# A graph kernel's start: the scan of all x behind two pairs with a power of their own

## The chip, the cores and the metric

The kernel runs on one core of a Trainium2 chip, written in Bass: every engine has an instruction list of its own, in the order in which the code calls its functions, and the lists meet only at semaphores. The metric is device time of one execution in microseconds, the median of the runs. Engines in the profile: PE (TensorE), PEld (its weight loads), DVE (VectorE), ACT (ScalarE), POOL (GpSimd) and SP (SyncE, which issues the DMAs here).

## The reference

For each of 32 graphs of 256 nodes with 64 features, hidden width 192:

```python
mask = (adj > 0.0).astype(x.dtype)
W1a, W1b = (W1[:F], W1[F:])
xj_proj = x @ W1a
diff = x[:, :, None, :] - x[:, None, :, :]
h = jax.nn.relu(xj_proj[:, :, None, :] + diff @ W1b + b1)
hm = jnp.einsum('bjkh,bjk->bjh', h, mask)
deg = jnp.sum(mask, axis=-1)
x = _layernorm(x + hm @ W2 + deg[..., None] * b2, axis=-1)
```

Node j's term for neighbour k splits into u[j] (from x[j], W1a + W1b and b1) and v[k] (from x[k] and -W1b). So hm[j] is the sum over j's few neighbours of relu(u[j] + v[k]).

## The kernel before, in words

Graphs go in 16 pairs; a pair is four tiles of 128 nodes. For each pair:

- DVE compares the adjacency with zero (masks, L1583), counts per row (count_masks, L1591), and sorts the nodes by count: sort_key (L1627), PE's prefix sums (keys, L1155), ranks (L1636) and permutation (L1650).
- PE turns the masks and sorts their columns (turn_masks, L1171), ACT copies them (copy_maskT, L821), and PE numbers each row's neighbours (number_slots, L1188), which ACT copies as slotT (copy_slots, L828). DVE compares slotT with each slot number: select pieces 0 to 10 (L1759, L1762, L1771, L1776) give 0/1 matrices `hot`.
- PE sorts x (sort_x, L1201; excess_tail, L1209), ACT copies xs (L836), and PE makes u: hidden_u_main (L1236) and hidden_u_tail (L1244), copied by ACT with the bias (L845, L855). hidden_v (L1257) makes v, which ACT copies twice: high_v to float16 (vh, L863) and full_v to float32 (vf, L870). POOL subtracts (low_v, L661): v = vh + vl. "main" is the first 128 hidden columns, "tail" the other 64 of both graphs.
- For each unit (a group of slot pieces; main has units 0 to 6, tail 0 to 3, the last of both being joint), ACT seeds a PSUM bank with u (seed, L900 and L903; seed_joint, L914), PE adds the selected v with matmuls against `hot` (gather, L1327), and DVE adds the relu of the bank to `sums` (add, L1796; L1810 for the joint unit after ACT's clamp_small, L939). Main unit 0 goes over ACT (take_out, L932) and POOL (add_taken, L715). A bank is seeded again when its addition is done; there are two.
- PE projects `sums` with W2 (project, L1290) and undoes the sort (unsort_y, L1304). DVE adds the residual and takes statistics (L1832, L1842); POOL, ACT and DVE normalize, and SP stores.

So that vh holds v well, u and v are scaled by a power of two from a bound on v. Pair 0 has a power of its own, from the maximum of its x (first_max, L1689, then first_scales). All later pairs share one, from the maximum of all x: ACT sums |x| over four quarters of 512 KB (sum_chunk, L815), DVE takes the largest (most, L1685), PE spreads it over the partitions (spread_x, L1132), and DVE and POOL scale the weights (scales, L1720; scale_inputs, L693). The bank of `x_tops` is ring buffer 1, which set_banks(1) must mark ahead of the gathers.

The order of the work is written out by hand on each engine: a prologue, `body(pair)` for the pairs of the loop by `run`, and an epilogue for pairs 14 and 15. In `body`, `old` is the pair before, `new` and `second` the next two. On PE keep_busy issues matmuls of a constant that nobody reads.

```python
def spread_x():
    eng.wait_ge(x_most_ready, 1)
    eng.wait_ge(ident32_ready, 1)
    eng.wait_ge(bound_ready[0], 1)
    eng.matmul(x_tops, x_most[:, 0:1].to_broadcast([P, P]), ident32[:, :], start=True,
               stop=True).then_inc(x_sums_ready[1], 1)
```

## Time and profile before

| | |
|---|---|
| time, median of 3 runs | 252.78 us (252.77 to 252.83) |
| the profiled execution: its span, first to last instruction | 250.9 us |
| PE busy | 235.9 us (94%) |
| DVE busy | 226.6 us (90%) |
| ACT busy | 209.8 us (84%) |
| POOL busy | 121.4 us (48%) |
| mean granted TensorE clock | 0.977 |

The profile comes from one execution; a busy share is an average over the start, the loop and the end, which have different limits. The clock of TensorE is given as a share of 2.4 GHz; its lower level, 1.2 GHz, shows as 0.50. "Idle before" in a row is the time for which the engine stood still ahead of the instruction, with the instruction that ended it.

### The profile page before, as it was taken

Reading aid. Unit: us, or ns where it says so; the run is one execution under the profiler, and the core shown is the slowest. Engines: PE = TensorE matmul, PEld = TensorE weight load, DVE = VectorE, ACT = ScalarE, POOL = GpSimd, SP = SyncE. Lnnn points to the kernel's source line nnn. Section 1 sums busy time; section 2 is a strip of 40 time slices with the busy share of each in tenths; the row PEclk is TensorE's granted clock in tenths of the full one; section 3 lists DMA queues with packets and bytes.
Section 4 is the critical chain, followed back from the end, with each engine's and each line's share of the span. In section 5 each row is a group of like instructions: output and inputs, shape, how many; then the busy total and the mean of one; then the engine's idle time right before and its main releaser. Section 6 shows DMA issues by size and latency. Waiting matters only on the chain. (4 is left out here: it accounts for less than half of the span.)

```text
span 250.9 us, 9244 instructions
## 1 busy us (share of the span) xinstructions
PE 235.9 (94%) x2810; PEld 188.7 (75%) x2813; DVE 226.6 (90%) x778; ACT 209.8 (84%) x572; POOL 121.4 (48%) x288
## 2 busy tenths in 40 slices
PE   7947989999999999999999999999999999998992
PEld 2524758888787878787888878887878888886761
DVE  4757699999999999999999999999999999997763
ACT  2384888989998989899899999898999989987631
POOL 1124444363645637463736364563736483576225
PEclk9985899999999999999999999999999999999998
DMA  6983003221212213131313021221310110000002
GB/s 201 357 325 106 3 4 123 70 84 30 70 54 78 73 55 96 44 107 42 106 39 107 14 74 59 64 82 47 105 44 25 43 46 0 25 24 1 3 8 63
DMA packets 10550, 18.20 MB, mean 73 GB/s; under 512 B 1296, under 2 KB 7696, under 8 KB 10512
## 3 DMA queue, kind: packets, MB, share of 16 engines
q1 hardware_dynamic: 10512, 17.73, 21.7%
q8 instruction: 19, 0.31, 0.5%
q14 instruction: 19, 0.16, 0.2%
HBM read 15.63 MB, written 2.10 MB: 71 GB/s over the span
## 5 line engine op out<-in xcount | busy, mean ns | idle before, releaser
L1327 PE MATMUL ring<-hot,vh 128*128 128x128 bf16 (+9 forms) x768 | 117.4, 255 | 1.3 <-ACT ring L914 1.0
L1327 PE MATMUL ring<-hot,vl 128*128 128x128 bf16 (+9 forms) x768 | 116.3, 251 | 0.0
L1796 DVE SCALAR_TENSOR_TENSOR sums<-ring,sums 128x256 f32<-128x256 f32 (+10 forms) x240 | 97.8, 428 | 4.3 <-PE ring L1327 1.9
L1327 PEld LDWEIGHTS ring<-hot,vh 128*128 128x128 f16 (+1 forms) x768 | 62.0, 104 | 23.6 <-issue 16.8
L1327 PEld LDWEIGHTS ring<-hot,vl 128*128 128x128 f16 (+1 forms) x768 | 61.9, 103 | 2.4
L661 POOL TENSOR_TENSOR vl<-vf,vh 128x384 f16<-128x384 f32 x32 | 29.7, 929 | 63.2 <-ACT vf L870 59.4
L903 ACT COPY ring<-u_sb 128x192 f32<-128x192 f32 (+8 forms) x160 | 49.3, 359 | 7.4 <-DVE sums L1796 7.4
L900 ACT COPY ring<-u_sb 128x512 f32<-128x512 f32 (+1 forms) x80 | 43.3, 559 | 0.4 <-issue 0.2
L715 POOL TENSOR_TENSOR sums<-taken,sums 128x512 f32<-128x512 f32 x16 | 20.7, 1292 | 27.1 <-ACT taken L932 27.1
L821 ACT CAST maskT<-bx 128x512 bf16<-128x512 f32 x32 | 18.5, 586 | 14.3 <-PE bx L1171 13.8
L1771 DVE TENSOR_SCALAR hot<-slotT 128x944 bf16<-128x944 f16 (+6 forms) x112 | 28.6, 280 | 0.0
L1591 DVE TENSOR_REDUCE counts<-mask 128x8 f32<-128x1024 bf16 x16 | 19.4, 1214 | 0.1
L828 ACT CAST slotT<-bx 128x512 f16<-128x512 f32 x32 | 18.9, 592 | 0.0
L1290 PEld LDWEIGHTS bx<-w2ms,sums 128*128 128x128 f32 x128 | 17.9, 192 | 1.3 <-DVE sums L1824 0.6
L1304 PE MATMUL bx<-y_sb,permT 128*128 128x64 f32 x128 | 18.6, 272 | 0.0
L1290 PE MATMUL bx<-w2ms,sums 128*128 128x64 f32 x128 | 17.9, 263 | 0.4 <-DVE sums L1824 0.4
L863 ACT CAST vh<-bx 128x384 f16<-128x384 f32 x32 | 15.4, 482 | 3.2 <-PE bx L1257 3.2
L1304 PEld LDWEIGHTS bx<-y_sb,permT 128*128 128x128 f32 x128 | 16.6, 191 | 0.9 <-ACT y_sb L884 0.5
L1188 PE MATMUL bx<-maskT,cst_half 128*128 128x128 bf16 x128 | 16.1, 221 | 0.1
L1583 DVE TENSOR_SCALAR mask<-adj_sb 128x1024 bf16<-128x1024 f32 x16 | 11.0, 688 | 5.4 <-DMA adj_sb<-adj 5.4
L1257 PE MATMUL bx<-w1vs,xT_sb 64*128 64x192 f32 x128 | 15.5, 362 | 0.3 <-ACT u_sb L855 0.3
L870 ACT COPY vf<-bx 128x384 f32<-128x384 f32 x32 | 15.5, 489 | 0.0
(119 smaller groups left out, 463.7 us busy)
## 6 DMA issues: line engine op xcount, KB each, us to landing
adj_sb<-adj SPq DMA_DIRECT2D x16, 512.0 KB, 3.7
x_sb<-x_pairs SPq DMA_DIRECT2D x16, 128.0 KB, 2.3
xT_sb<-xT SPq DMA_DIRECT2D x16, 128.0 KB, 2.1
x_all<-x SPq DMA_DIRECT2D x4, 512.0 KB, 7.9
out<-o_sb SPq DMA_DIRECT2D x16, 128.0 KB, 1.7
wts<-weights SPq DMA_DIRECT2D x1, 417.0 KB, 4.8
cst_general<-general SPq DMA_DIRECT2D x1, 256.0 KB, 3.2
cst_half<-half SPq DMA_DIRECT2D x1, 137.0 KB, 3.1
```

The source lines that it names most:

```text
L661: eng.tensor_tensor(vl[pair.side][:, c, :], vf[:, c, :], vh[pair.side][:, c, :], ALU.subtract).then_inc(vl_ready, 1)
L715: eng.tensor_tensor(to, taken[piece][:, :, :], to, ALU.add).then_inc(taken_added, 1)
L821: eng.copy(maskT[:, g * NT:g * NT + NT, :].rearrange("p t r -> p (t r)"), (bx1, bx2)[g][:, :]).then_inc(maskT_copied, 1)
L828: eng.copy(slotT[:, g * NT:g * NT + NT, :].rearrange("p t r -> p (t r)"), (bx0, bx1)[g][:, :]).then_inc(slots_copied, 1)
L900: last = eng.copy(to, u.unsqueeze(1).broadcast_to([P, sum(map(whole, pieces)), n, P]))
L903: last = eng.copy(view(pair, part, unit, piece), u[:, :, 0:PIECES[piece][2]])
L1290: eng.matmul(to[:, g * O:g * O + O], sums[pair.side][:, NT + g * NT + t, :], w2ms[scaled(pair)][:, :], start=(g == 0), stop=False, skip_gr ...
L1304: last = eng.matmul(bx3[:, (TILES + c) * O:(TILES + c + 1) * O], permT[pair.side][:, c, :], y_sb[:, t * 2 + g, :], start=True, stop=True)
L1327: return eng.matmul(to if part == "main" else to[g * HT:g * HT + HT], values, selection, start=False, stop=final, skip_group_check=True)
L1591: eng.tensor_reduce(counts[pair.side][:, :, :].rearrange("p g c -> p (g c)"), mask[pair.side][:, :, :].rearrange("p c (k n) -> p (c k) n", ...
L1771: eng.tensor_scalar(to[:, :, :, off:off + n], slots, float(MARK + s), None, ALU.is_equal).then_inc(hot_ready, 1)
L1796: eng.scalar_tensor_tensor(out=to, in0=view(pair, part, unit, piece), scalar=0.0, in1=to, op0=ALU.max, op1=ALU.add).then_inc(added[part], 1)
```

## The change

Pairs 0 and 1 both take a power of their own, from the maximum of both pairs' x (`OWN_BOUND = 2`). The common power is needed from pair 2 on. So the scan, the spread and the second set of weights move behind the start of both pairs. `x_tops` moves from the ring to the bank bx0, so set_banks(1) no longer waits for it; keys of pair 2, the next to write there, does. 14 dummy matmuls (keep_busy_between) come ahead of turn_masks of pair 1. Pair 1's x, its xT and pair 2's adjacency are loaded ahead of the scans' data. The orders of all engines, prologue, `body` and epilogue, are written anew.

```diff
+OWN_BOUND = 2
...
-        w_sums, x0_sum, x_tops = ring[1][:, 0:H], ring[1][:, 512:513], ring[1][:, 512 + P:512 + 2 * P]
+        w_sums, x0_sum = ring[1][:, 0:H], ring[1][:, 512:513]
+        x_tops = bx0[:, N:N + P]
...
-            return 0 if not pair.general and isinstance(pair.n, int) and pair.n == 0 else 1
+            return 0 if not pair.general and isinstance(pair.n, int) and pair.n < OWN_BOUND else 1
...
             eng.dma_start(wts[:, :], weights[:, :]).then_inc(weights_loaded, 16)
+            load_x(Pair(0, 1))
             load_xT(Pair(0, 0))
...
             load_adj(Pair(0, 1))
+            load_xT(Pair(0, 1))
+            load_adj(Pair(0, 2))
             for c in range(X_CHUNKS):
                 eng.dma_start(x_all[:, c, :], x_all_v[:, c, :]).then_inc(x_all_loaded[c], 16)
-            load_x(Pair(0, 1))
-            load_xT(Pair(0, 1))
-            load_adj(Pair(0, 2))
...
             def spread_x():
 
                 eng.wait_ge(x_most_ready, 1)
                 eng.wait_ge(ident32_ready, 1)
-                eng.wait_ge(bound_ready[0], 1)
+                eng.wait_ge(vh_ready, 2 * OWN_BOUND - 1)
+                eng.wait_ge(vf_ready, 2 * OWN_BOUND - 1)
...
                     eng.wait_ge(bound_ready[0], 1)
-                    eng.wait_ge(x_top_ready, 1)
...
             def keys(pair):
+                if not pair.general and isinstance(pair.n, int) and pair.n == OWN_BOUND:
+                    eng.wait_ge(x_top_ready, 1)
...
+            def keep_busy_between(n):
+
+                eng.wait_ge(w_top_ready, 1)
+                for _ in range(n):
+                    eng.matmul(ring[1][:, 0:512], ones[:, 0:P], ones[:, :], start=True, stop=True)
...
             def first_max():
-                eng.wait_ge(x_loaded[0], 16)
-                eng.tensor_reduce(x_max0[:, :], x_sb[0][:, :, :].rearrange("p c f -> p (c f)"), AX.X, ALU.max,
-                                  apply_absolute_value=True).then_inc(x_max0_ready, 1)
+                for k in range(OWN_BOUND):
+                    eng.wait_ge(x_loaded[k], 16)
+                    eng.tensor_reduce(x_max0[:, k:k + 1], x_sb[k][:, :, :].rearrange("p c f -> p (c f)"), AX.X, ALU.max,
+                                      apply_absolute_value=True).then_inc(x_max0_ready, 1)
+                eng.wait_ge(x_max0_ready, OWN_BOUND)
+                eng.tensor_reduce(x_max01[:, :], x_max0[:, :], AX.X, ALU.max).then_inc(x_max01_ready, 1)
```

The new PE `body`, in short: rest of project(old), main 1 and 2 of the pair, hidden_v(new), unsort_y(old), main 3 around keys(second), excess_main(new), main 4, turn_masks(second), tail 2, the first half of tail 0 of new, turn_perm(new), main 5 around number_slots(second), main 6, tail 3, the rest of tail 0 of new, sort_x(second), excess_tail(second), tail 1 of new, hidden_u_main(second), main 0 of new, hidden_u_tail(second). Before, hidden_v of a pair stood in one pass and its tail 0 in the next. In the epilogue's DVE order the additions after start_sums of pair 15 were tail 4, main 4, tail 7, main 7 of pair 14, and are now main 4, main 7, tail 4, tail 7.

Three places in the orders, as lists of instructions (line, operation, out<-in, shape, count; the line numbers of the changed kernel are its own). First ACT from its first copies of pair 0, before; x_abs is the scan, u_sb the u copies, vh and vf the v copies:

```order
L821 CAST maskT<-bx 128x512 x2
L815 ACTIVATE x_abs,x_sum<-x_all 128x1024
L828 CAST slotT<-bx 128x512
L815 ACTIVATE x_abs,x_sum<-x_all 128x1024
L836 COPY xs<-bx 128x256
L815 ACTIVATE x_abs,x_sum<-x_all 128x1024
L828 CAST slotT<-bx 128x512
L815 ACTIVATE x_abs,x_sum<-x_all 128x1024
L855 ACTIVATE u_sb<-bx,b1s 128x256
L845 ACTIVATE u_sb<-bx,b1s 128x256 x2
L863 CAST vh<-bx 128x384
```

The same place now:

```order
L830 CAST slotT<-bx 128x512 x2
L838 COPY xs<-bx 128x256
L847 ACTIVATE u_sb<-bx,b1s 128x256 x2
L857 ACTIVATE u_sb<-bx,b1s 128x256
L817 ACTIVATE x_abs,x_sum<-x_all 128x1024
L872 COPY vf<-bx 128x384
L865 CAST vh<-bx 128x384
L817 ACTIVATE x_abs,x_sum<-x_all 128x1024 x2
L872 COPY vf<-bx 128x384
L865 CAST vh<-bx 128x384
L817 ACTIVATE x_abs,x_sum<-x_all 128x1024
```

The four scans stood between the slot, xs and u copies; now the first comes behind the u copies, the next two between the v copies and the last behind them.

Second PE, from the dummy matmuls (ones) ahead of excess_main of pair 0:

```order
L1375 MATMUL ring<-ones 128x512 x3
L1143 MATMUL ring<-ones 128x512 x2
L1225 MATMUL bx<-perm,excess 128x128 x4
L1236 MATMUL bx<-xs,w1abs 128x256 x2
L1244 MATMUL bx<-xs,w1abs 128x256
L1132 MATMUL ring<-ident,x_most 128x128
L1257 MATMUL bx<-w1vs,xT_sb 128x192 x4
L1143 MATMUL ring<-ones 128x512 x2
L1155 MATMUL bx<-reaches,cst_order 128x64 x3
```

The same place now:

```order
L1403 MATMUL ring<-ones 128x512
L1253 MATMUL bx<-perm,excess 128x128 x4
L1264 MATMUL bx<-xs,w1abs 128x256 x2
L1272 MATMUL bx<-xs,w1abs 128x256
L1285 MATMUL bx<-w1vs,xT_sb 128x192 x4
L1403 MATMUL ring<-ones 128x512 x3
L1169 MATMUL ring<-ones 128x512 x2
L1183 MATMUL bx<-reaches,cst_order 128x64 x3
L1409 MATMUL ring<-ones 128x512 x14
```

The matmul of x_most, which stood between hidden_u_tail (128x256) and hidden_v (w1vs), is gone from here. hidden_v has moved ahead of the dummies and of the first setting of a ring bank, and 14 more dummies stand between keys and turn_masks (perm, mask) of pair 1.

Third ACT around the v copies of pair 2 in its pass, from the seed of main 3 (128x472); 128x4x96 and 128x4x28 seed main 4, 128x512 tail 0 of pair 2, and the four 128x2 rows tail 2:

```order
L903 COPY ring<-u_sb 128x472
L863 CAST vh<-bx 128x384
L870 COPY vf<-bx 128x384
L903 COPY ring<-u_sb 128x4x96
L903 COPY ring<-u_sb 128x4x28
L863 CAST vh<-bx 128x384
L900 COPY ring<-u_sb 128x512
L870 COPY vf<-bx 128x384
```

The same place now:

```order
L905 COPY ring<-u_sb 128x472
L865 CAST vh<-bx 128x384
L872 COPY vf<-bx 128x384 x2
L905 COPY ring<-u_sb 128x4x96
L905 COPY ring<-u_sb 128x4x28
L865 CAST vh<-bx 128x384
L905 COPY ring<-u_sb 128x2x96
L905 COPY ring<-u_sb 128x2x28
L905 COPY ring<-u_sb 128x2x72
L905 COPY ring<-u_sb 128x2x48
L902 COPY ring<-u_sb 128x512
```

The second vf copy has moved from the end of this stretch ahead of main 4's seed, and tail 2's seeds, which stood ahead of the stretch, now follow the second vh copy, with tail 0's seed behind them.

## Rows read from the trace of the kernel before

**Rows 1.** The page's head.

```profile
span 250.9 us, 9244 instructions
```

**Rows 2.** Windows: stretch, length; PE, PEld, DVE, ACT, POOL busy; clock; DMA share, GB/s.

```profile
50.66:227.03 176.37, 176.12 (x2246) 146.64 (x2242) 173.47 (x606) 163.70 (x452) 95.22 (x222) 1.00 0.18 57
```

**Rows 3.** Windows of DVE alone: stretch, length, busy, clock, DMA share, GB/s.

```profile
0.00:43.00 43.00, 30.76 (x97) 0.88 0.45 156
```

**Rows 4.** Timeline of the start: start us, length, engine, line, operation, tiles, [idle before].

```profile
9.64 0.69 DVE L1583 TENSOR_SCALAR mask<-adj_sb 128x1024 bf16<-128x1024 f32 x1 [0.46 <-DMA adj_sb<-adj]
...
10.37 1.22 DVE L1591 TENSOR_REDUCE counts<-mask 128x8 f32<-128x1024 bf16 x1
...
11.71 0.41 DVE L1689 TENSOR_REDUCE x_max<-x_sb 128x1 f32<-128x256 f32 x1
...
12.85 1.06 ACT L815 ACTIVATE x_abs<-x_all 128x1024 f32<-128x1024 f32 x1
...
13.02 0.15 DVE L1698 TENSOR_SCALAR power<-bound 128x1 int32<-128x1 int32 x1
...
13.53 0.88 DVE L1711 TENSOR_SCALAR w1abs<-w1ab,up_bits 128x256 f32<-128x256 f32 x1
...
13.54 0.73 POOL L650 TENSOR_TENSOR xb<-db,x_sb 128x256 f32<-128x256 f32 x1
...
14.34 0.31 DVE L1712 TENSOR_SCALAR w1vs<-wts,up_bits 128x192 f32<-128x192 f32 x1
...
15.93 0.67 PE L1244 MATMUL bx<-xs,w1abs 128*128 128x256 f32 x2 [0.76 <-ACT slotT L828]
...
17.07 0.85 ACT L845 ACTIVATE u_sb<-bx,b1s 128x256 f32<-128x256 f32 x2
...
18.75 0.80 PE L1132 MATMUL ring<-ident,x_most 128*128 128x128 f32 x2 [2.15 <-DVE x_most L1685]
...
19.48 1.65 PE L1257 MATMUL bx<-w1vs,xT_sb 64*128 64x192 f32 x8
...
22.79 0.50 ACT L863 CAST vh<-bx 128x384 f16<-128x384 f32 x1
```

**Rows 5.** Windows of PE: stretch, length, busy, granted clock, DMA share, GB/s.

```profile
17.50:18.00 0.50, 0.00 (x0) 0.50 0.37 137
```

**Rows 6.** Timeline of PE: two runs of dummy matmuls (keep_busy).

```profile
1.61 4.88 PE L1375 MATMUL ring<-ones 128*128 128x512 bf16 x11 [1.61 <-DVE ones L1576]
...
7.37 1.46 PE L1375 MATMUL ring<-ones 128*128 128x512 bf16 x6
```

**Rows 7.** Timeline of PE: tail unit 1 of pair 0, hidden_u_tail of pairs 1, 2.

```profile
29.86 0.25 PE L1327 MATMUL ring<-hot,vh 128*64 128x128 bf16 x2
...
30.61 0.70 PE L1244 MATMUL bx<-xs,w1abs 128*128 128x256 f32 x2
...
43.34 0.65 PE L1244 MATMUL bx<-xs,w1abs 128*128 128x256 f32 x2
```

**Rows 8.** Timeline of one pass in the loop: hidden_v, v copies and vl of pair 3.

```profile
59.99 0.92 PE L1257 MATMUL bx<-w1vs,xT_sb 64*128 64x192 f32 x8
...
62.33 0.67 ACT L903 COPY ring<-u_sb 128x384 f32<-128x384 f32 x2 [0.32 <-DVE sums L1796]
...
63.19 0.40 PE L1327 MATMUL ring<-hot,vh 128*64 128x488 bf16 x2
...
63.31 0.59 ACT L900 COPY ring<-u_sb 128x512 f32<-128x512 f32 x1
...
64.38 0.91 POOL L661 TENSOR_TENSOR vl<-vf,vh 128x384 f16<-128x384 f32 x1 [1.37 <-ACT vf L870]
...
64.57 0.39 PE L1171 MATMUL bx<-perm,mask 128*128 128x128 bf16 x4
```

**Rows 9.** Timeline of the end: the joint unit of pair 14.

```profile
229.61 0.65 ACT L914 COPY ring<-u_sb 128x96 f32<-128x96 f32 x3 [1.35 <-DVE sums L1796]
...
230.41 0.21 PE L1327 MATMUL ring<-hot,vh 128*128 128x124 bf16 x1 [1.05 <-ACT ring L914]
```

More of the change, by code:

```diff
@@ L993, in body @@
                     high_v(pair, 1)
+                if has(-1):
+                    seed(old, "tail", 2)
+                if has(0):
                     seed(pair, "tail", 0)
-                    full_v(pair, 1)
+                if has(1):
+                    copy_maskT(new, 0)
                 if has(-1):
@@ L1379, in body @@
                 if has(0):
-                    gather(pair, "main", 6, 3, 4)
-                    gather(pair, "tail", 3)
+                    gather(pair, "main", 1, 0, 1)
+                if has(-1):
+                    project(old, 5, 6)
+                if has(0):
+                    gather(pair, "main", 1, 1, 4)
+                    gather(pair, "main", 2)
+                if has(1):
+                    hidden_v(new)
+                if has(-1):
+                    unsort_y(old)
+                if has(0):
+                    gather(pair, "main", 3, 0, 1)
@@ new lines, in body @@
+                if has(2):
+                    keys(second)
+                if has(0):
+                    gather(pair, "main", 3, 1, 4)
+                if has(1):
+                    excess_main(new)
+                if has(0):
+                    gather(pair, "main", 4)
+                if has(2):
+                    turn_masks(second, 0)
+                if has(0):
+                    gather(pair, "tail", 2)
+                if has(1):
+                    gather(new, "tail", 0, 0, 2)
+                    turn_perm(new)
@@ new lines, in body @@
+                if has(2):
+                    turn_masks(second, 1)
+                if has(0):
+                    gather(pair, "main", 5, 0, 1)
+                if has(2):
+                    number_slots(second, 0)
+                if has(0):
+                    gather(pair, "main", 5, 1, 4)
+                if has(2):
+                    number_slots(second, 1)
+                if has(0):
+                    gather(pair, "main", 6)
+                    gather(pair, "tail", 3, 0, 3)
+                if has(1):
+                    gather(new, "tail", 0, 2, 3)
@@ L1382, in body @@
+                if has(0):
+                    gather(pair, "tail", 3, 3, 4)
+                if has(1):
+                    gather(new, "tail", 0, 3, 4)
                 if has(2):
```

616 lines of the change are left out of this document (313 added, 303 removed).

## Prediction, made before the changed kernel ran

> **What bounds the kernel now.** I read the page first. The profiled execution's span is 250.9 us [rows 1]; the three timed runs have a median of 252.78 us (252.77 to 252.83), and I take the 1.9 us between the two as lying outside the span and unchanged. Runs of this kernel can be told apart at about 0.2%, which is 0.5 us.
>
> Next the stretches. From the start of pair 2's sums to that of pair 15's there are 176.37 us, 13.57 a pair; PE is busy for 176.12 of them and DVE for 173.47 [rows 2]. Both are full, so no order of the tasks can win much there, and a new wait of either is paid some 14 times. What is loose is the start: up to 43.00 us, where DVE has selected the first slots of pair 2, it was busy for 30.76 us and so idle for 12.24 [rows 3].
>
> Then the start in order of time [rows 4], to see what pair 0 waits for. ACT scans the four quarters of x, 1.06 us each, the second at 12.85, between the copies that PE needs: hidden_u_tail of pair 0 (15.93) had waited 0.76 us for a slot copy, and the u copies end at 17.92 (17.07 + 0.85). PE's next instruction in its queue spreads the maximum of all x. It waits for the last scan until 18.75, the last 2.15 us of it idle, although pair 0 uses a power of two of its own and does not need it. Only behind it comes hidden_v, at 19.48 and for 1.65 us. The same matmuls take 0.92 us later [rows 8]: the granted clock was 0.50 by then, the lower of its two levels, 1.2 GHz [rows 5]. Pair 0's last v copy ends at 23.29.
>
> **The change, part by part.**
>
> *Maximum of two pairs.* It adds a second maximum over x on DVE (0.41 us, as the first one) and a small one over two columns (0.15, an estimate, as the operation of one column at 13.02), 0.56 us in all. In return the mask of pair 1 (0.69) and its count (1.22) no longer stand ahead of it. The scaled weights w1abs are ready at 14.41 now (13.53 + 0.88); 14.41 - 1.91 + 0.56 = 13.1. On SP's queue pair 1's x now goes ahead of its adjacency and of the scans' 2 MB, whose data come some 1.4 us later than now, still well ahead of the first scan.
>
> Those 0.88 us lie beside POOL's addition for xb of pair 0 (13.54 to 14.27), which the change moves back; w1vs, right behind, took 0.31 for three quarters of the columns. The Trainium skill, "GPSIMD Engine Reference", section "1. Specifications", says that POOL shares its SBUF interfaces with VectorE and contends with some of its instructions. By that rule w1abs would take some 0.41 and the sum below would be 249.6; no row shows w1abs alone, and I keep 0.88.
>
> *Scans behind pair 0's copies.* A hidden matmul takes 0.7 us, and the u copies end 1.3 us behind the one that they wait for (16.60 to 17.92). From 13.1: 13.8, then 15.1 for the copies, against 17.92. hidden_v follows at once: 15.1 + 0.92 = 16.0, against 21.13, a lead of 5.1 us. The first scan runs beside it on ACT. Two scans now stand between the four v copies: 16.0 + 4 x 0.46 (0.50 less an overlap) + 2 x 1.05 = 20.0, against 23.29. So 1.8 of the 5.1 us go to the scans, and the lead is 3.3. PE has 19 dummy matmuls in this time; at the upper level one takes 0.21 to 0.24 us (1.46 for 6, [rows 6]), some 4.2 us in all, so they end with the copies, at 20.2, and cost nothing.
>
> *Pair 0's gathers.* turn_masks of pair 1 starts at 20.2. ACT has one more scan then, and both parts of number_slots and sort_x of pair 1 now stand ahead of the first gather, which I put at 23.3. hidden_u_tail of pair 1 then has only that gather, the xs copy, hidden_u_main and one more gather ahead of it, 2.4 us: 25.7, against 30.61 [rows 7], a lead of 4.9.
>
> *Owed behind it.* Three things that stood ahead of that matmul now follow it: the gather of tail unit 1 (0.75, from 29.86 to 30.61), excess_main (0.3, four matmuls like those at 64.57 in [rows 8], less their drain) and the spread of the maximum (0.4, half of the 0.73 from 18.75 to 19.48 at the lower level). Then PE has two new waits: the spread waits for the first v copies of pair 1, and keys of pair 2 waits for DVE's maximum over the spread row, with main unit 3 and the rest of pair 0 queued behind it, and DVE's ranks of pair 2 waiting for keys. I bound them by nothing, if ACT and DVE come early, and by 2.15 us, the wait that is removed, if they come as late as now. I take 0.5, the length of a copy, as ACT has copies alone there, no scans. So 4.9 - 0.75 - 0.3 - 0.4 - 0.5 = 2.95: hidden_u_tail of pair 2 moves from 43.34 to about 40.4. DVE can follow: it has 12.24 us of idle time up to there and adds 0.56. **Start: -3.0 us**, bounds -1.3 (2.15 for the waits) and -4.2 (no waits, half of the owed steps in PE's gaps). POOL's scaling of pair 2's weights moves behind its corrections for pair 2; I find it ready some 0.7 us before hidden_u_main of pair 2, and at no cost.
>
> *The loop.* The instructions are the same, and the lags between engines stay but for one: the first gather of a pair (tail unit 0) stood in the pass after its hidden_v, and half of it now stands in the same pass, behind tail unit 2. It waits for hidden_v, four ACT copies and POOL's two vl. For pair 3 now [rows 8], hidden_v ends at 60.91 and the second vl at 65.29, 4.4 us later; without the seed that moves out of this chain (0.59, some 0.5 with overlap), 3.9. PE's work ahead: 63.19 - 60.91 = 2.3 for unsort_y, main 3, keys and excess_main, 1.4 for tail 2 and half of main 4 (to 64.57), 0.4 for the other half, 0.2 for the masks, less 0.1 for a piece of main 2: 4.2. Slack 0.3. At main 4 it is about nothing: its seed (ending at 63.00, 2.1 us behind hidden_v, after a wait of 0.32 for DVE) gets one more copy ahead of it, which fills that wait, and PE comes 2.3 us behind hidden_v. At tail 2, whose four seeds now follow the second vh copy, it is no more. I take 0.035 us a pair, 14 times: **+0.5**, bounds -0.2 (DVE's small gaps) and the first rival.
>
> *The end.* ACT idled 1.35 us for DVE before it seeded pair 14's joint unit, and PE then 1.05 us for that seed [rows 9]. DVE's addition of main's piece 7, which releases it, now stands ahead of two additions on tail instead of behind them: **-0.3**, bounds 0 and -0.6. The other moves at the end lie beside the wait for the last unsort_y.
>
> Sum: 252.78 - 3.0 + 0.5 - 0.3 = **250.0 us**.
>
> **Rivals.**
>
> *A wait in every pass makes it slower* (0.12). Place: the gather of tail unit 0 behind hidden_v of its own pair. If the chain of copies and vl is longer than its 4.4 us of now, because DVE holds ACT at the seed of main 4, PE stands still in each of 14 pairs, and PE is full. It decides from 3.3 / 14 = 0.24 us a pair on; at 0.35 the time is 252.78 - 3.3 + 4.9 = 254.4. For it: slacks of 0.3, nothing and nothing. Against it: ACT's wait here is for DVE, and the copy that moves ahead fills it.
>
> *The scan still holds PE, only later* (0.14); the change then does only in part what it says. DVE has the maximum over the spread row behind start_sums of pair 1 and main unit 2 of pair 0, which both depend on ACT. With 2.15 us there and nothing at the end: 252.78 - 1.3 + 0.5 = 252.0. Against it: DVE has 12.24 us of idle time in the start and needs a quarter of it to come early.
>
> *The clock falls in the start* (0.08). PE has gaps ahead of hidden_v of pair 0 and behind it. In the trace the clock fell while PE stood idle from 16.60 on [rows 4, 5]. If it falls near 15 us, the 14 dummies ahead of turn_masks take 0.44 each (4.88 for 11 at the lower level, [rows 6]), 6.2 us instead of 3.0, and the start gains nothing: 252.78 - 3.0 + 3.2 = 253.0, no difference that can be told. Against it: these gaps are below 1 us. The Trainium skill, "TensorE: Matmul & The Clock Gate", section "HAM oscillation — how this bites in real kernels", says that idle stretches between bursts of matmuls put the clock down, so that the next burst starts slow; the trace agrees at 17.5 us, and by that rule the 0.9 us ahead of hidden_v speaks for the fall and the dummies against it.
>
> *The new order also closes gaps in the loop* (0.06): DVE's idle 2.9 us there (176.37 - 173.47) shrink by half, and the 0.5 falls away: 252.78 - 3.0 - 0.3 - 1.45 = 248.0.
>
> **How the numbers follow.** My forecast has 0.60; with its terms at their good bounds it gives 252.78 - 4.2 - 0.2 - 0.6 = 247.8. The later scan (252.0) and the better loop (248.0) belong in the range, and with 0.4 more for the loop beside the later scan it is 247.8 to 252.4. It leaves out the slower loop, the clock, and little else. Faster by over 0.2%: 0.60 + 0.14 + 0.06 = 0.80. Within 0.2%: the clock, 0.08. Slower by over 0.2%: the loop, 0.12.
>
> **What would show it.** Right: hidden_v of pair 0 between 15 and 16 us at a granted clock of 1.00, hidden_u_tail of pair 2 near 40.4, and 13.5 to 13.6 us a pair in the loop. Wrong: a granted clock of 0.50 beside the dummies; a PE wait of over 1 us at the spread or at keys of pair 2; a PE wait in each pass, at tail unit 0 for vl or at main 4 for its seed, and 13.8 us a pair or more.

## The result and the profile after

The changed kernel takes 248.19 us (median of 4 runs, 247.75 to 248.31), the kernel before 252.78 in the same comparison (252.44 to 252.83): ratio 0.9817, 95% interval 0.9801 to 0.9833, so 4.6 us or 1.8% faster. The prediction was 250.0, with 247.8 to 252.4 around it. Of the three terms of its sum one missed by much: the start gave -5.0 where -3.0 was put; the loop gave +0.7 for +0.5, the end -0.2 for -0.3.

The page of the profile after, its head and the row of busy times, answering to [rows 1]:

```profile
span 246.4 us, 9293 instructions
...
PE 235.1 (95%) x2823; PEld 189.8 (77%) x2827; DVE 227.5 (92%) x780; ACT 207.2 (84%) x572; POOL 123.3 (50%) x288
```

The span is 4.5 us shorter, and PE's busy time only 0.8 (235.1 for 235.9), with 14 more dummy matmuls in it (3.2 us). So what went is mostly waiting, and in the start matmuls at the lower clock: up to hidden_u_tail of pair 2 PE was idle for 8.2 us before and is for 4.6 now, and the mean granted clock of that stretch went from 0.88 to 1.00.

Windows from hidden_u_tail of pair 2 to that of pair 15 (stretch, length; PE, PEld, DVE, ACT, POOL busy; clock; DMA share, GB/s), first the kernel before, then the changed one:

```profile
43.34:220.53 177.19, 176.83 (x2252) 147.49 (x2250) 174.27 (x607) 165.13 (x456) 93.27 (x218) 1.00 0.20 61
```

```profile
38.35:216.26 177.91, 177.54 (x2253) 149.74 (x2250) 174.46 (x606) 162.36 (x455) 94.75 (x215) 1.00 0.20 64
```

The two windows hold the same work but for a few instructions. The left ends give the start, 43.34 - 38.35 = 4.99 us; the lengths give the loop, +0.72; what is left of the spans behind the right ends gives the end, 250.9 - 220.53 = 30.37 against 246.4 - 216.26 = 30.14. DVE, idle for 12.24 us up to its selects of pair 2 before [rows 3], stands so in the start now (stretch, length, busy, clock, DMA share, GB/s):

```profile
0.00:38.00 38.00, 31.40 (x100) 1.00 0.47 164
```

It does 0.64 us more work in 5 us less. The timeline of the start, answering to [rows 4] and [rows 7], in groups by engine (POOL and DVE, ACT, PE):

```profile
10.21 0.61 POOL L603 TENSOR_TENSOR db<-deg,wts 128x256 f32<-128x256 f32 x1
...
11.30 0.35 DVE L1757 TENSOR_SCALAR w1abs<-w1ab,up_bits 128x256 f32<-128x256 f32 x1
11.56 0.32 DVE L1758 TENSOR_SCALAR w1vs<-wts,up_bits 128x192 f32<-128x192 f32 x1
...
11.60 0.37 ACT L838 COPY xs<-bx 128x256 f32<-128x256 f32 x1
...
13.60 0.47 ACT L857 ACTIVATE u_sb<-bx,b1s 128x256 f32<-128x256 f32 x1
13.95 1.06 ACT L817 ACTIVATE x_abs<-x_all 128x1024 f32<-128x1024 f32 x1
...
18.55 0.48 ACT L865 CAST vh<-bx 128x384 f16<-128x384 f32 x1
...
12.07 0.70 PE L1264 MATMUL bx<-xs,w1abs 64*128 64x256 f32 x4
12.70 0.70 PE L1272 MATMUL bx<-xs,w1abs 128*128 128x256 f32 x2
14.21 0.92 PE L1285 MATMUL bx<-w1vs,xT_sb 64*128 64x192 f32 x8 [0.81 <-ACT u_sb L857]
...
19.27 0.39 PE L1199 MATMUL bx<-perm,mask 128*128 128x128 bf16 x4
...
23.45 0.70 PE L1264 MATMUL bx<-xs,w1abs 64*128 64x256 f32 x4 [0.53 <-ACT xs L838]
...
24.54 0.65 PE L1272 MATMUL bx<-xs,w1abs 128*128 128x256 f32 x2
...
29.10 0.46 PE L1159 MATMUL bx<-ident,x_most 128*128 128x128 f32 x2
29.95 0.27 PE L1183 MATMUL bx<-reaches,cst_order 128*128 128x64 bf16 x3 [0.39 <-DVE x_top L1766]
```

To be seen here: w1abs takes 0.35, not 0.88, with no POOL instruction beside it (POOL's db is over at 10.82, and xb, which lay beside w1abs before, now comes at 17.01); hidden_u_tail waits for nothing; hidden_v of pair 0 comes at 14.21 for 0.92 us, against 19.48 for 1.65 [rows 4]; PE has no wait of 2.15 any more, the longest from here to hidden_u_tail of pair 2 are 0.81, 0.53 and 0.39. ACT has no idle time in its rows from 13.95 to 27.8. The granted clock, in windows of PE (stretch, length, busy, clock, DMA share, GB/s), answering to [rows 5]:

```profile
14.00:18.00 4.00, 3.79 (x25) 1.00 0.80 328
18.00:28.00 10.00, 9.20 (x106) 1.00 0.25 81
```

At the end ACT's seed of pair 14's joint unit and the gather behind it wait no more, where 1.35 and 1.05 us stood [rows 9]:

```profile
224.26 0.65 ACT L916 COPY ring<-u_sb 128x96 f32<-128x96 f32 x3
```

### The profile page after: what moved, and what is told of

Read it like the earlier page. It is cut to its first block, busy times and chain, and to the rows that moved or that the text cites. A ratio compares the mean times of both kernels' runs of the same rounds, so it can differ in the third digit from the quotient of the medians.

```text
span 246.4 us, 9293 instructions
## 1 busy us (share of the span) xinstructions
PE 235.1 (95%) x2823; PEld 189.8 (77%) x2827; DVE 227.5 (92%) x780; ACT 207.2 (84%) x572; POOL 123.3 (50%) x288
## 4 chain that ended last, share of the span: by engine, by line
PE 91%; ACT 4%; issue 2%; DVE 1%; POOL 1%; ACTq 0%; DVEq 0%; POOLq 0%
PE ring L1355 44%; PE bx L1332 6%; PE bx L1285 6%; PE bx L1318 5%; PE bx L1264 4%; PE bx L1321 4%; PE bx L1199 3%; PE bx L1272 3%; PE bx L1216 3%; PE bx L1229 3%; PE ring L1403 3%; PE bx L1297 2%; PE bx L1253 2%; PE bx L1219 1%; ACT x_abs L817 1%
## 5 line engine op out<-in xcount | busy, mean ns | idle before, releaser
L1355 PE MATMUL ring<-hot,vh 128*128 128x128 bf16 (+9 forms) x768 | 115.0, 254 | 0.5
L1355 PEld LDWEIGHTS ring<-hot,vh 128*128 128x128 f16 (+1 forms) x768 | 60.8, 103 | 16.2 <-issue 6.6
L905 ACT COPY ring<-u_sb 128x192 f32<-128x192 f32 (+8 forms) x160 | 50.7, 366 | 11.6 <-DVE sums L1842 11.6
L663 POOL TENSOR_TENSOR vl<-vf,vh 128x384 f16<-128x384 f32 x32 | 31.1, 972 | 48.1 <-ACT vf L872 32.9
L823 ACT CAST maskT<-bx 128x512 bf16<-128x512 f32 x32 | 18.7, 596 | 13.6 <-PE bx L1199 13.6
L1332 PEld LDWEIGHTS bx<-y_sb,permT 128*128 128x128 f32 x128 | 15.6, 191 | 3.7 <-issue 2.9
L1332 PE MATMUL bx<-y_sb,permT 128*128 128x64 f32 x128 | 17.8, 280 | 0.5 <-ACT y_sb L886 0.5
L830 ACT CAST slotT<-bx 128x512 f16<-128x512 f32 x32 | 17.4, 591 | 0.2 <-PE bx L1216 0.2
L617 POOL TENSOR_TENSOR excess<-deg,given 128x4 bf16<-128x4 f32 x16 | 3.5, 217 | 24.8 <-DVE given L1710 24.8
L1788 DVE SCALAR_TENSOR_TENSOR sums<-u_sb,bx 128x768 f32<-128x768 f32 x16 | 15.1, 944 | 0.0
```

The source lines that it names most:

```text
L663: eng.tensor_tensor(vl[pair.side][:, c, :], vf[:, c, :], vh[pair.side][:, c, :], ALU.subtract).then_inc(vl_ready, 1)
L905: last = eng.copy(view(pair, part, unit, piece), u[:, :, 0:PIECES[piece][2]])
L1332: last = eng.matmul(bx3[:, (TILES + c) * O:(TILES + c + 1) * O], permT[pair.side][:, c, :], y_sb[:, t * 2 + g, :], start=True, stop=True)
L1355: return eng.matmul(to if part == "main" else to[g * HT:g * HT + HT], values, selection, start=False, stop=final, skip_group_check=True)
```

## The experiments

A ratio is that of a kernel to the kernel before on the same chip; a span and a position come from its profile. "Lead" means how much earlier than in the kernel before. On the other chips the kernel before itself took from 251.42 to 254.24 us. Profiles differ ahead of every edit, too: the first 14 dummy matmuls, which begin at 1.6, take from 4.75 to 6.16 us in these runs, and keys of pair 0 behind them stands anywhere from 6.75 to 7.57 (7.28 before, 7.05 after).

### 1. The changed kernel without its 14 dummy matmuls

```diff
             keys(Pair(0, 1))
-            keep_busy_between(14)
             turn_masks(Pair(0, 1), 0)
```

> The changed kernel (248.2 us) without the 14 dummy matmuls ahead of turn_masks of pair 1. Theory (the dummies keep the clock): PE then stands idle from 16.4 us until DVE's perm of pair 1 at 19.0, as it did in the kernel before from 16.6 to 18.75, the granted clock falls to 0.50 there and the next few microseconds of PE work (turn_masks, bank setting, number_slots, sort_x, first gathers, some 3.5 us at the upper level) take up to twice as long: 249.2 to 250.7 us. Rival (ACT is the bound from 14 to 28 us and hides slower matmuls): 247.9 to 248.4 us, whatever the clock does.

Measured: 249.34 us, ratio 0.9856 (0.9826 to 0.9885). Timeline of PE, then a window of PE (columns as above):

```profile
19.10 0.59 PE L1199 MATMUL bx<-perm,mask 128*128 128x128 bf16 x4 [2.72 <-ACT vh L865]
```

```profile
19.00:20.00 1.00, 0.90 (x9) 0.50 0.97 265
```

turn_masks starts no earlier than with the dummies (19.10 for 19.27): they cover a wait for the v copies, and cost 0.17. Without them the clock drops to its lower level within that wait and is up again near 22 us; hidden_u_tail of pair 1 comes at 25.21, 0.67 later. By the ratios the dummies are worth about 1 us of the 4.6, within some 0.8 either way. In the profile 0.67 of it lies in the start; another 0.6 lies in one pass of the loop (14.28 us), where sort_x waits 0.41 us for its x, and nothing ties that to the dummies.

### 2. The mask of pair 1 ahead of the maximum again

```diff
             prepare_weights()
+            masks(Pair(0, 1))
+            count_masks(Pair(0, 1))
             count_given(Pair(0, 0))
             first_max()
...
             scale_down(0)
-            masks(Pair(0, 1))
-            count_masks(Pair(0, 1))
             count_least(Pair(0, 1))
```

> The changed kernel with one thing undone on DVE: the mask of pair 1 and its counts stand ahead of the maximum over x again. Theory (the path from the maximum over x through w1abs to the u copies sets the start): the maximum comes 1.9 us later (0.69 + 1.22), or 2.9 if the mask waits for its data as well, and all of it passes on: 250.1 to 251.1 us, with hidden_v of pair 0 at 16.1 to 17.1 instead of 14.21. Rival (slack of ACT and PE behind it takes half, as pair 1's mask itself comes earlier): 249.2 us or less.

Measured: 253.38 us, ratio 1.0007 (0.9977 to 1.0038): the whole gain is gone, far more than expected. Timeline of DVE and PE, then a window of PE:

```profile
10.44 0.69 DVE L1626 TENSOR_SCALAR mask<-adj_sb 128x1024 bf16<-128x1024 f32 x1 [1.60 <-DMA adj_sb<-adj]
...
14.80 0.35 DVE L1757 TENSOR_SCALAR w1abs<-w1ab,up_bits 128x256 f32<-128x256 f32 x1
...
13.41 0.59 PE L1151 MATMUL ring<-x_max,ones 128*128 128x1 f32 x2 [3.18 <-DVE x_max L1736]
...
19.75 0.92 PE L1285 MATMUL bx<-w1vs,xT_sb 64*128 64x192 f32 x8 [0.72 <-ACT u_sb L857]
```

```profile
14.00:18.00 4.00, 4.00 (x28) 0.50 0.81 331
```

w1abs comes 3.5 us later: 1.9 for the mask and its count, 1.6 for the adjacency, which DVE then waits for. It loads behind pair 1's x now, but that alone need not be the reason: in experiment 6, with the old order of loads, it came as late (10.49). The maximum's sum (add_first_up) stands early in PE's queue, so PE is idle for 3.18 us, the clock falls, and hidden_v is 5.5 us late. With the scans still behind pair 0's copies, nothing of the lead is left: this reordering on DVE is a condition for the gain.

### 3. The four scans back among the slot and xs copies

```diff
+            sum_chunk(0)
             copy_slots(Pair(0, 0), 0)
+            sum_chunk(1)
             copy_slots(Pair(0, 0), 1)
+            sum_chunk(2)
             copy_xs(Pair(0, 0))
+            sum_chunk(3)
```

(and their four calls behind the u copies and among the v copies taken out)

> The changed kernel with the four scans of ACT back among the copies of slots and xs of pair 0, as before; nothing else. Theory (the place of the scans is worth about half of the gain): the first slot copy waits for a scan whose data land near 12.5 us, the u copies end near 19.5 us instead of 14.07, hidden_v follows, and as no scan stands between the v copies then, these end near 22.5 instead of 19.0 (20.0 with the last scan): 2.5 us later, 250.7 us. Rival (ACT's work is the same in sum and it is the bound to 28 us, so the order does not matter): 248.7 us or less. Second rival (the clock falls in PE's wait for the u copies too): 252 us.

Measured: 257.02 us, ratio 1.0144 (1.0095 to 1.0193), beyond every theory's price. Timeline of ACT and PE:

```profile
13.73 1.06 ACT L817 ACTIVATE x_abs<-x_all 128x1024 f32<-128x1024 f32 x1 [3.22 <-DMA x_all<-x]
...
18.29 1.22 PE L1264 MATMUL bx<-xs,w1abs 64*128 64x256 f32 x4 [5.84 <-ACT xs L838]
...
25.25 4.37 PE L1409 MATMUL ring<-ones 128*128 128x512 bf16 x14
```

Three prices add up. The first scan waits 3.22 us for data that now load behind pair 1's; the xs copy comes behind three scans, so PE stands for 5.84 us; and the clock falls, so that the dummies, which begin at 25.25 for 16.25, take 4.37 us for 3.19 and hold up turn_masks (29.46). In the changed kernel's load order the scans must stand late.

### 4. The kernel before with only the spread moved behind hidden_v of pair 0

```diff
-            spread_x()
             hidden_v(Pair(0, 0))
+            spread_x()
             set_banks(1)
```

> The kernel before (252.8 us) with one thing changed on PE: the spread of the maximum stands behind hidden_v of pair 0 instead of ahead of it. Theory (hidden_v behind the scan is what costs in the kernel before): hidden_v starts at 17.95 us, with the u copies, instead of 19.48, pair 0's v copies end 1.5 us earlier, and the time falls by as much: 251.3 us. Rival (pair 1's sort is the bound there: DVE's chain from the spread maximum to the common power stands ahead of pair 1's key, and turn_masks of pair 1 waited 1.44 us for its perm): the spread comes 0.8 us later, keys and perm of pair 1 with it, and the time rises: 253.3 us.

Measured: 254.75 us, ratio 1.0078 (1.0048 to 1.0107): slower, as the rival had it, and by more than its 0.5 us. Timeline of PE:

```profile
18.25 1.65 PE L1257 MATMUL bx<-w1vs,xT_sb 64*128 64x192 f32 x8 [1.58 <-ACT u_sb L845]
...
22.77 0.34 PE L1155 MATMUL bx<-reaches,cst_order 128*128 128x64 bf16 x3 [0.66 <-DVE reaches L1627]
...
24.85 0.61 PE L1171 MATMUL bx<-perm,mask 128*128 128x128 bf16 x4 [1.74 <-DVE perm L1650]
```

hidden_v does come 1.2 us earlier. But DVE has the common power's chain ahead of pair 1's sort, and that chain starts 1.1 us later: keys at 22.77 (22.16 before), turn_masks at 24.85 (23.91). So the 2.15 us at the spread [rows 4] were PE's longest wait, but what followed was bound by DVE, which the spread releases. Taking the wait away from PE alone is worth less than nothing.

### 5. The kernel before with only the maximum ahead of the mask

```diff
             prepare_weights()
-            masks(Pair(0, 1))
-            count_masks(Pair(0, 1))
             count_given(Pair(0, 0))
...
             first_scales()
+            masks(Pair(0, 1))
+            count_masks(Pair(0, 1))
             count_least(Pair(0, 1))
```

(on PE, add_first_up ahead of sort_x of pair 0)

> The kernel before (252.8 us) with the maximum over x and the scaled weights ahead of the mask and counts of pair 1 on DVE, and the sum over the partitions early on PE; the scans stay where they were. Theory (two bounds stand side by side in the start of the kernel before, this path and ACT's scans between the copies; either alone holds pair 0): w1abs is ready near 11.7 us instead of 14.41, but xs and the second slot copy still wait for two and three scans, the u copies still end near 17.9, and the time stays: 252.5 to 253.1 us. Rival (this path alone holds the start, as the changed kernel with the masks first lost all of the gain): about 250 us.

Measured: 252.64 us, ratio 1.0001 (0.9975 to 1.0028), no change, as the theory had it. Timeline of DVE and PE:

```profile
11.78 0.34 DVE L1711 TENSOR_SCALAR w1abs<-w1ab,up_bits 128x256 f32<-128x256 f32 x1
...
15.76 0.67 PE L1244 MATMUL bx<-xs,w1abs 128*128 128x256 f32 x2 [0.86 <-ACT slotT L828]
```

w1abs is there 2.3 us earlier, and hidden_u_tail 0.17: beside the late weights stood a second bound, the copies behind ACT's scans, for which it now waits 0.86 us. The wait at the spread is unchanged (2.14).

### 6. The kernel before with only the scans behind the u copies (pair 0 alone with a power of its own)

```diff
             high_v(Pair(0, 0), 1)
+            sum_chunk(3)
...
             turn_masks(Pair(0, 1), 1)
+            spread_x()
+            set_banks(1)
             number_slots(Pair(0, 1), 0)
```

(scans 0 to 2 likewise ahead of and between the copies; DVE's maximum and scaling behind pair 1's sort)

> The kernel before with the scans behind pair 0's u copies and between its v copies, and the spread and the common power behind pair 1's sort, on ACT, PE and DVE; the maximum over x stays behind pair 1's mask and counts, and only pair 0 has a power of its own. Theory (two bounds side by side, as above): the u copies are held by w1abs alone (14.41) and end near 16.4 instead of 17.9, pair 1's keys no longer wait for the common power, its perm comes some 2 us earlier unless DVE waits for the mask of pair 2; so 250.3 to 251.5 us. Rival (pair 1 must have a power of its own, else the late scan returns as a wait ahead of hidden_u_main of pair 1): 252.5 us or more.

Measured: 254.62 us, ratio 1.006 (1.0035 to 1.0085): the rival's time, but not at the rival's place, as hidden_u_main of pair 1 (30.59) waits for nothing. PE waits 1.63 us for POOL's excess, behind a mask of pair 1 whose adjacency DVE waited 1.85 us for (0.46 before), and 2.62 for DVE's reaches of pair 1, ahead of which DVE had waited 2.64 us for the adjacency of pair 2. Behind that wait of PE the clock is down: turn_masks takes 0.58 us at 23.64, for 0.39 in the changed kernel.

### 7. Both, with the dummies and the mask of pair 2 later, still one power of its own

The edits of 5 and 6 together, 14 dummies behind keys of pair 1, masks(Pair(0, 2)) behind the scaling:

```diff
             hidden_v(Pair(0, 0))
             keys(Pair(0, 1))
+            keep_busy_between(14)
```

> Both edits of the two runs above in the kernel before, with the 14 dummies ahead of turn_masks of pair 1 and the mask of pair 2 behind its sort; still only pair 0 has a power of its own. Theory (the order of the start makes the gain, not the second power as such): the u copies end near 14.2 us, the scans near 20, the common power is on POOL by 22 and the weights of pair 1 by 23.5, when hidden_u_main of pair 1 asks for them: most of the 5 us of the start come, 248.2 to 249.7 us. Rival (the second power is what frees the start): DVE stands still for the scan ahead of pair 0's selects, and hidden_u_main of pair 1 for its weights, 2 us or more: 250.5 us or more.

Measured: 251.39 us, ratio 0.9948 (0.9922 to 0.9974). Timeline of DVE, then of PE:

```profile
22.96 0.16 DVE L1692 TENSOR_REDUCE x_most<-x_sum 128x1 f32<-128x4 f32 x1 [1.99 <-ACT x_abs L815]
...
27.74 0.70 PE L1236 MATMUL bx<-xs,w1abs 64*128 64x256 f32 x4 [0.49 <-POOL w1vs L698]
```

Each of the two alone gained nothing or lost; together, with the dummies, they give 1.3 us, and the rest of the 4.6, 3.3 us, is left to the second pair's own power with its loads and the new orders (by subtraction, not by a run of its own). The rows show what the second power frees: pair 1 with the common power needs the scan, its spread and the second weights ahead of hidden_u_main (27.74, against 23.45 in the changed kernel).

### 8. The changed kernel with POOL busy beside w1abs

```diff
+            eng.tensor_tensor(beside0[:, :, :], db[0][:, :, :], x_sb[0][:, :, :], ALU.add)
+            eng.tensor_tensor(beside1[:, :, :], db[0][:, :, :], x_sb[0][:, :, :], ALU.add)
```

(two additions that nobody reads, with pair 0's xb behind them, from 11.33 to 13.48)

> The changed kernel with three additions on POOL (the one for xb of pair 0 and two like it into tiles that nobody reads) from 10.8 to 13 us, beside DVE's w1abs and w1vs. Theory (POOL's additions slow this DVE operation, as the kernel before showed 0.88 us for w1abs beside one, and the changed kernel 0.35 without): w1abs takes 0.7 to 0.9 us, hidden_u_main of pair 0 starts 0.2 to 0.4 us later, and the time is 248.4 to 248.7 us. Rival (w1abs was slow in the kernel before for another reason): 0.35 us as now, and 248.2 us.

Measured: 251.02 us, ratio 0.9927 (0.9905 to 0.9949). Timeline of DVE and POOL:

```profile
12.00 0.90 DVE L1762 TENSOR_SCALAR w1abs<-w1ab,up_bits 128x256 f32<-128x256 f32 x1
12.82 0.78 DVE L1763 TENSOR_SCALAR w1vs<-wts,up_bits 128x192 f32<-128x192 f32 x1
...
12.02 0.72 POOL L759 TENSOR_TENSOR beside<-db,x_sb 128x256 f32<-128x256 f32 x1
```

w1abs takes 0.90 for 0.35 and w1vs 0.78 for 0.32; each ends just behind the POOL addition beside it (12.90 behind 12.74, 13.60 behind 13.48). So the 0.88 of w1abs before [rows 4] was POOL beside it. The 2.8 us that the kernel loses are more than the 1.0 us on these two rows: hidden_u_tail of pair 0 is 0.9 later (0.4 of it from ahead of the added work, keys of pair 0 at 7.48 for 7.05), that of pair 1 2.5, and three selects and the perm of pair 1 on DVE meet POOL again (1.71 us for 0.89, 1.40 for 0.78).

### 9. The changed kernel with add_small first in DVE's pass

```diff
             def body(pair, has=always):
+                if has(-2):
+                    add_small(older)
```

(and the call further down taken out)

> The changed kernel with DVE's addition of the small pieces (the last one into the sums of a pair, which PE's project waits for) moved ahead of the first count and the first select in each pass of the loop. Theory (DVE is full in the loop, 147.76 of 150.62 us, and PE's 0.15 to 0.2 us a pair ahead of the second half of project only mirror that): the wait moves elsewhere, 13.65 to 13.72 us a pair as now, and the time stays within 0.3 us: 247.9 to 248.5. Rival (project behind this addition is what the new loop lost: 1.93 us more in ten passes than before): 13.6 us a pair or less, and 246.8 to 247.3 us.

Measured: 250.48 us, ratio 0.987 (0.9848 to 0.9892); the time missed both theories. Ordinary passes are unchanged (13.64 to 13.83), as the theory had it, so this addition is not what the loop waits for. Two passes grew to 15.07 and 15.03, by one select in each, here with the POOL instruction beside it:

```profile
123.86 1.28 POOL L717 TENSOR_TENSOR sums<-taken,sums 128x512 f32<-128x512 f32 x1 [1.87 <-ACT taken L934]
123.92 1.38 DVE L1817 TENSOR_SCALAR hot<-slotT 128x576 bf16<-128x576 f16 x1
```

Elsewhere this select takes 0.30. In these two passes it starts 0.11 and 0.06 us behind POOL's addition of main unit 0 and ends 0.18 and 0.16 behind that addition's end; in all other passes it starts ahead of it. So by the times POOL's addition holds it, as in experiment 8. In the changed kernel the select is ahead by only 0.02 and 0.03 us in the same two passes (94.25 and 121.86), so a shift of a tenth of a microsecond on DVE costs 1.1 us each time. The profiled execution is the slowest of the six (251.88); by the ratio the kernel lost 1.3 us, and how often the others met POOL is not recorded.

### 10. The changed kernel with the old order of the last additions

```diff
+            add(Pair(0, 14), "tail", 4)
             add(Pair(0, 14), "main", 4)
+            add(Pair(0, 14), "tail", 7)
             add(Pair(0, 14), "main", 7)
-            add(Pair(0, 14), "tail", 4)
-            add(Pair(0, 14), "tail", 7)
```

> The changed kernel with the old order of four additions of pair 14 at the end on DVE (tail 4, main 4, tail 7, main 7). Theory (the addition of main's piece 7 releases ACT's seed of the joint unit): ACT waits for DVE again and PE some 0.7 us for that seed, of which PE's seven dummy matmuls and DVE's additions behind give some back: 248.4 to 248.9 us. Rival (the end is DVE's, in whatever order): 248.2 us, with PE's wait back and no time lost.

Measured: 249.19 us, ratio 0.9834 (0.9808 to 0.9861). Timeline of PE:

```profile
225.97 0.21 PE L1355 MATMUL ring<-hot,vh 128*128 128x124 bf16 x1 [0.93 <-ACT ring L916]
```

The wait of [rows 9] is back, 0.93 for 1.05, and in the profile the end takes 31.13 us for 30.14. By the ratio it is 0.4 us, which the intervals do not separate from nothing. The place is shown; the sign rests on the profile, and the size is not shown.

### 11. The changed kernel with the fourth scan behind pair 0's tail seeds

```diff
             high_v(Pair(0, 0), 1)
-            sum_chunk(3)
...
             seed(Pair(0, 0), "tail", 2)
+            sum_chunk(3)
```

(13 dummies instead of 14, and DVE's maximum over the scans behind start_sums of pair 1)

> The changed kernel with the fourth scan moved from behind pair 0's v copies to behind the seeds of tail unit 2, ahead of pair 1's v copies; DVE's largest of the sums moves behind start_sums of pair 1, and there are 13 dummies instead of 14. Theory (between 14 and 28 us ACT is the bound, and this scan of 1.15 us stands ahead of copies that PE waits for): the mask copies of pair 1 start at 19.4 us instead of 19.97, hidden_u_main of pair 1 some 0.8 us earlier; pair 1's v copies pay back some 0.3: 247.4 to 247.9 us. Rival (ACT's work up to 28 us is the same in sum, and what comes early ahead of the scan comes late behind it: pair 1's v copies and keys of pair 2): 248.2 us or more.

Measured: 248.76 us, ratio 0.9807 (0.9787 to 0.9828), the same as the change. hidden_u_tail of pair 1 comes 0.36 earlier (24.18) and that of pair 2 0.27 later (38.62): ACT, without a gap there, pays the 1.06 us at either place.

### 12. The changed kernel with project in one piece again

```diff
-                    project(old, 2, 5)
-                if has(0):
-                    gather(pair, "main", 1, 0, 1)
-                if has(-1):
-                    project(old, 5, 6)
+                    project(old, 2, 6)
                 if has(0):
-                    gather(pair, "main", 1, 1, 4)
+                    gather(pair, "main", 1)
```

> The changed kernel with one thing put back on PE in the loop: the whole second half of project of the last pair (its products with w2ms and w2ts) ahead of the first gather of main 1, as before the change, where the changed order puts that gather's first quarter ahead of the last product. In the changed kernel the passes of pairs 4 to 14 take 13.72 us, against 13.58 before; in a pass near 150 us PE stands some 0.2 us between the last w2ms product (begins 149.36, 0.56 long) and the first quarter of main 1 (149.93), right after ACT's copy of main 1's sums (149.25, ends some 149.8). Theory A, this place is what the loop lost: the last product then runs while ACT copies, main 1 waits no more, the passes come to 13.58 to 13.62 us, the median to 246.5 to 247.1 us, 0.4 to 0.7% under the changed kernel. Theory B, ACT or DVE bounds the pass and PE's stop there only shows it: PE stops elsewhere in the pass instead (ahead of the gathers of main 2 or tail 0), the passes stay at 13.70 to 13.76 and the median within 0.3 us of 248.2. Theory C, the order was put so because DVE needs main 1 early: DVE's addition of main 1 comes later, 13.8 us a pass and 249 us or more.

Measured: 247.18 us (246.94 to 247.36, 6 runs), ratio 0.9789 (0.9762 to 0.9815), the fastest kernel of the study; its interval overlaps that of the changed one, but the spans of its 6 runs are 245.1 to 245.5, against 245.9 to 246.4 in 4 of the changed one, on another chip. First the place in the changed kernel, ACT's two seeds and PE:

```profile
149.25 1.14 ACT L902 COPY ring<-u_sb 128x512 f32<-128x512 f32 x2
...
149.36 0.56 PE L1318 MATMUL bx<-w2ms,sums 128*128 128x64 f32 x4
149.93 0.23 PE L1355 MATMUL ring<-hot,vh 128*128 128x128 bf16 x1
...
150.05 0.44 PE L1321 MATMUL bx<-w2ts,sums 128*128 128x128 f32 x2
```

Then the same place in the experiment, and keys in a pass that stayed long, with DVE's reaches, for which it waits:

```profile
176.18 0.56 PE L1318 MATMUL bx<-w2ms,sums 128*128 128x64 f32 x4
176.57 0.44 PE L1321 MATMUL bx<-w2ts,sums 128*128 128x128 f32 x2
176.85 0.22 PE L1355 MATMUL ring<-hot,vh 128*128 128x128 bf16 x1
...
111.11 0.23 DVE L1666 TENSOR_TENSOR reaches<-rest,cst_order 128x72 bf16<-128x72 bf16 x1
...
111.59 0.25 PE L1183 MATMUL bx<-reaches,cst_order 128*128 128x64 bf16 x3 [0.16 <-issue]
```

In the changed kernel the first quarter of main 1 starts 0.57 behind the last w2ms matmuls, by the times held by the first of the two seeds; in the experiment the last product follows 0.39 behind them and main 1 waits for nothing. Windows of two of its passes, a short one and a long one:

```profile
65.47:78.98 13.51, 13.51 (x176) 11.56 (x174) 13.44 (x49) 12.49 (x36) 7.32 (x17) 1.00 0.17 51
...
106.46:120.22 13.76, 13.60 (x176) 11.35 (x174) 13.44 (x47) 12.48 (x36) 7.45 (x17) 1.00 0.19 65
```

The passes of pairs 4 to 14 take 13.66 on the mean, against 13.72 in the changed kernel and 13.58 before: theory A holds for half of the loss. Five passes are as short as most were before the change (13.50 to 13.59). The other five, one after another, are to 0.02 us what they were in the changed kernel (13.67 to 13.89). The whole window from pair 2 to pair 15 is 177.18 us, as long as before the change (177.19). In those five long passes keys comes 4.91 to 5.17 us behind hidden_u_tail instead of 4.86 to 4.95, and DVE, whose rows have gaps of 0.30 and 0.26 us (at 92.5 and 120.1) and none between, runs that much later. Why its order catches up so slowly was not tried and stays open.

## Why the prediction was right or wrong

**What bounds the kernel.** The reading that the loop is full and the start loose held. The reading of the start missed two points. First, it put PE's longest wait, 2.15 us at the spread [rows 4], down to the last scan. That scan's sum was there at 16.82. The row names DVE's x_most, and DVE's rows of the kernel before show why that was late:

```profile
17.20 0.69 DVE L1583 TENSOR_SCALAR mask<-adj_sb 128x1024 bf16<-128x1024 f32 x1 [2.55 <-DMA adj_sb<-adj]
...
18.55 0.15 DVE L1685 TENSOR_REDUCE x_most<-x_sum 128x1 f32<-128x4 f32 x1
```

DVE stood 2.55 us for the adjacency of pair 2, and x_most came behind that mask and three selects. The change also loads this adjacency earlier; x_most moved alone ahead of the mask was not tried. Second, it took hidden_v behind that wait as the path. Experiments 4 to 6 show two more bounds at once, ACT's copies behind the scans beside the late w1abs, and DVE's common-power chain ahead of pair 1's sort. The change takes all away together; each part alone gained nothing or lost.

**Maximum of two pairs.** Predicted: w1abs ready at 13.1; measured 11.65. Of the 1.45, 0.53 is the step that kept 0.88 us for w1abs although POOL's addition was to move away. The trace before had only the contended row; the shorter time was to be had from w1vs, right behind and nearly clear of POOL, at 0.31. By the rule of the Trainium skill ("GPSIMD Engine Reference", section "1. Specifications"), that POOL shares its SBUF interfaces with VectorE and contends with some of its instructions, the sum was 249.6; experiment 8 agrees, 0.90 with POOL beside it and 0.35 without. Another 0.46 is the mask's own wait for its DMA, which stood in [rows 4] and was not taken off with the mask. Some 0.46 is left. Half of it, 0.23, lies ahead of the change: keys of pair 0 stands at 7.05 for 7.28, as the first dummies took 4.91 us for 5.83, which by their spread over the runs is chance. No experiment divides the rest.

**Scans behind pair 0's copies.** Predicted: u copies end at 15.1, v copies at 20.0; measured 14.07 and 19.03. The order of events and the steps between were as predicted; the 1.0 us is the lead of the weights, cut by a new bound: hidden_u_main (12.07) now starts behind the xs copy (ends 11.97) and excess_main ahead of it on PE, not behind w1abs. That the scans' data come 1.4 us later, "still well ahead of the first scan", was closer than that: in experiment 3, with the same order of loads, the first scan could start at 13.73, 2.4 us later than before (11.33), and the changed kernel starts it at 13.95.

**Pair 0's gathers.** Predicted hidden_u_tail of pair 1 at 25.7; measured 24.54, the same 1.0 and 0.2 more.

**Owed behind it.** Predicted 1.95 us, measured 6.07 - 4.99 = 1.08. The half microsecond for the new waits was about right (0.39 at keys of pair 2), and so were the moved steps; but PE's smaller waits in that stretch before (0.31, 0.17 and 0.36) closed and were not counted. Together with the 1.16 us up to pair 1 that is the whole miss of the start.

**The clock.** Predicted at 1.00 throughout, with 0.08 on a fall; it stayed at 1.00. Over PE waits of 0.81 and 0.53 us it did not fall, nor over 1.70 in experiment 8; in experiments 1 and 2, over 2.72 and 3.18, it did. The Trainium skill ("TensorE: Matmul & The Clock Gate", section "HAM oscillation — how this bites in real kernels") says that idle stretches put the clock down: these two runs agree, and the gap ahead of hidden_v was not one that did it. That the dummies cost nothing held within 0.17 us.

**The loop.** Predicted +0.5, measured +0.72, but the step named the wrong place. The slacks at tail unit 0, main 4 and tail 2 held. What was overlooked is the first quarter of main 1 ahead of project's last product: it waits for ACT's seed, which experiment 12 shows and which costs about 0.65 us in 10 passes. The other part comes with DVE running late in five passes, whose cause is open. Over pairs 4 to 14 the loss is 1.4 us; the pass from pair 2 to 3 (13.57 for 13.95) and that into pair 15 (13.40 for 13.77) give 0.7 back, so the near-right sum is partly chance.

**The end.** Predicted -0.3, measured -0.23. The mechanism was the one named, and experiment 10 brings its wait back; but the 1.05 us are gone whole, and 0.8 come back further on.

**The sum.** The forecast was 1.8 us too slow, and the measured time lies 0.4 us from the good end of the range. The start, -5.0, went beyond the good bound of -4.2 that it was given; the total stayed inside because the loop and the end did not come at their good bounds as well, which is luck. None of the three signs of being right came as written: hidden_v of pair 0 stood at 14.21 and not between 15 and 16, though at a clock of 1.00; hidden_u_tail of pair 2 at 38.35 and not near 40.4; the loop took 13.69 us a pair and not 13.5 to 13.6. None of the signs of being wrong came either. What held is the mechanism: pair 0 freed of the scan, the lead carried to pair 2 with part of it owed, and a small price in the loop.

**The rivals.** None occurred. The wait of the later scan is down to the 0.39 us at keys; that DVE's idle time is what kept it small, as argued, no run shows. The fall of the clock was held off by the dummies: without them it comes (experiment 1).

## What to carry to other kernels

A start has several bounds side by side, and the longest wait in it need not be the one that decides: follow what each released instruction goes on to release, on every engine, before a wait is priced as a gain. When a change separates two instructions that stood beside each other on POOL and DVE, take the uncontended duration from the nearest row without the neighbour. Before DVE's instructions are moved against POOL's, look which of the two will start first. Where an order splits a block to put a piece of another ahead of its end, ask which engine prepares that piece, and when.

## What the runs showed of the hardware

Some DVE operations that meet a running POOL addition are not over before it is. In experiment 8 w1abs and w1vs took 0.90 and 0.78 us for 0.35 and 0.32 and ended 0.16 and 0.12 behind the additions beside them; in the kernel before, w1abs ended 0.14 behind xb's (14.41, 14.27); in experiment 9 a select of 0.30 us took 1.38, twice. So in these rows the price is what is left of POOL's instruction, and a few hundredths of a microsecond decide who pays it: where the same select starts 0.02 and 0.03 us ahead in the changed kernel it takes 0.30, and POOL's addition 1.42 and 1.41 for 1.27. DVE's additions from PSUM beside the same POOL instruction keep their 0.42. In experiment 8 two added POOL additions of 0.7 us, with xb's brought ahead, cost 2.8 us of the kernel. A PE wait of some 3 us in the start is paid twice: behind it hidden_u_main took 1.23 us in experiment 2 for 0.70, and hidden_v came 2.0 us later than the late weights alone make it (5.5 for 3.5); in experiment 3 the dummy matmuls that are to keep the clock up took 4.37 us for 3.19, the first of them at the lower level, and held PE themselves.
